# Attention in a fused eight-batch program: another order of small work among the exponentials, and an opening on other engines

**Profiler page.** How to read it: one execution, slowest core, us unless ns; L and a number is a source line. 1 busy time by engine, 2 the same in 40 slices (tenths; PEclk the granted TensorE clock), 3 DMA queues, 4 the chain that set the end, 5 groups by cost and what they waited for, 6 DMA issues and landing times. The chain is left out here.

```text
span 1449.3 us, 20705 instructions
## 1 busy us (share of the span) xinstructions
PE 1046.4 (72%) x6676; PEld 776.7 (54%) x6676; DVE 889.2 (61%) x1950; ACT 529.7 (37%) x1026; POOL 468.9 (32%) x646
## 2 busy tenths in 40 slices
PE   3229999936656551799995565579878888889585
PEld 3219999932322251799995344235444444445254
DVE  5786656525888659565653784545555655656375
ACT  1203333323344310233332232245554544545432
POOL 0436555337776102655542774010110110100000
PEclk9999999977788655899998687789999999999878
DMA  8102222211010020222221111433233233232002
GB/s 275 53 5 61 54 58 52 45 51 37 20 28 15 0 59 0 51 53 56 56 52 41 53 51 52 124 98 120 67 110 121 68 110 110 76 101 80 19 1 58
DMA packets 83428, 92.13 MB, mean 64 GB/s; under 512 B 20480, under 2 KB 53504, under 8 KB 83264
## 3 DMA queue, kind: packets, MB, share of 16 engines
q1 hardware_dynamic: 74240, 72.23, 16.8%
q0 software_dynamic: 9088, 18.63, 5.5%
HBM read 61.19 MB, written 30.67 MB: 63 GB/s over the span
## 5 line engine op out<-in xcount | busy, mean ns | idle before, releaser
L1338 ACT ACTIVATE a_PT<-a_scoret 128x512 f32<-128x512 f32 x320 | 184.3, 601 | 208.0 <-PE a_scoret L1432 107.1
L498 POOL DMA_INDIRECT m_XB<-xs_scratch,m_TOKEN x156 | 198.0, 1269 | 171.7 <-PE m_xp L592 116.4
L1232 DVE TENSOR_REDUCE a_RAW<-a_score 128x4 f32<-128x1024 f32 x128 | 155.3, 1219 | 147.9 <-PE a_score L1422 116.4
L521 DVE TENSOR_TENSOR m_H<-m_up,m_G 128x512 f32<-128x512 f32 x156 | 107.2, 687 | 135.5 <-issue 122.9
L1432 PE MATMUL a_scoret<-a_QPAD,a_K 128*128 128x512 f32 x320 | 158.2, 495 | 34.1 <-ACT a_PT L1338 31.9
L1419 PE MATMUL a_score<-a_KPAD,a_Q 128*128 128x512 f32 x320 | 157.1, 497 | 28.0 <-DMA a_KPAD<-qk_scratch 25.9
L658 POOL DMA_INDIRECT c_GB<-ys_scratch,SLOT x128 | 123.9, 968 | 99.7 <-issue 35.7
L622 PE MATMUL m_yp<-W,m_H 128*128 x1248 | 152.2, 275 | 1.9 <-DVE m_H L521 1.9
L622 PEld LDWEIGHTS m_yp<-W,m_H 128*128 128x128 f32 x1248 | 146.2, 192 | 2.3 <-issue 2.3
L566 ACT ACTIVATE m_G<-m_gp 128x512 f32<-128x512 f32 x156 | 93.2, 598 | 147.0 <-PE m_gp L605 146.2
L508 DVE CAST m_WC<-WS 128x2048 fp32r x78 | 96.8, 1241 | 20.9 <-PE m_up L605 6.1
(11 more groups left out here) (306 smaller groups left out, 2207.2 us busy)
## 6 DMA issues: line engine op xcount, KB each, us to landing
ys_scratch<-m_Y SPq DMA_DIRECT2D x78, 128.0 KB, 1.8
qk_scratch<-a_HI SPq DMA_DIRECT2D x32, 256.0 KB, 3.1
a_Q<-qk_scratch SPq DMA_DIRECT2D x32, 256.0 KB
a_K<-qk_scratch SPq DMA_DIRECT2D x32, 256.0 KB
a_KPAD<-qk_scratch SPq DMA_DIRECT2D x128, 48.0 KB
a_QPAD<-qk_scratch SPq DMA_DIRECT2D x128, 48.0 KB
WS<-in_w_dram SPq DMA_DIRECT2D x2, 2048.0 KB, 12.6
xs_scratch<-m_XN SPq DMA_DIRECT2D x16, 256.0 KB, 2.4
```

Source lines behind the costliest of these rows:

```text
L498: nc.gpsimd.indirect_dma_start(XB[:, i % IN, t, :], None, XS, bass.IndirectOffsetOnAxis(ap=TOKEN[:, at:at + 1], axis=0)).then_inc(rows_in[ ...
L521: nc.vector.tensor_tensor(H[:, i % 2, half, :], up[half][:], G[:, half, :], ALU.mult).then_inc(h_ready, 1)
L1232: nc.vector.tensor_reduce(out.rearrange("p o j -> p (o j)"), read, axis=AX.XY, op=ALU.max).then_inc(max_done, 1)
L1338: nc.scalar.activation(PT[:, s % 2, u, :], scoret[u % 2][:], ACT.Exp, scale=SCALE).then_inc(exp_done, 1)
```

**Old kernel.**

| | us |
|---|---|
| median of 3 runs (lowest, highest) | 1444.79 (1442.81, 1449.39) |
| the profiled execution's own time | 1451.07 |
| its span in the trace | 1449.3 |
| TensorE busy, share of the span | 1046.4, 72% |
| VectorE busy | 889.2, 61% |
| ScalarE busy | 529.7, 37% |
| GpSimd busy | 468.9, 32% |

**Computes.**

```python
def _layernorm(x, axis=-1, eps=1e-05):
    m = jnp.mean(x, axis=axis, keepdims=True)
    v = jnp.var(x, axis=axis, keepdims=True)
    return (x - m) / jnp.sqrt(v + eps)

# x (8, 512, 128), 16 heads of 8
qkv = jnp.einsum('bsm,qhdm->qbhsd', x, W_qkv)
Q, K, V = (qkv[0], qkv[1], qkv[2])
scale = 1.0 / np.sqrt(dk)
scores = jnp.einsum('bhqd,bhkd->bhqk', Q, K)
causal_mask = jnp.triu(jnp.ones((S, S), dtype=bool), k=1)
scores = jnp.where(causal_mask, NEG_INF, scores) * scale
attn = jax.nn.softmax(scores, axis=-1)
ctx = jnp.einsum('bhqk,bhkd->bhqd', attn, V)
concat = jnp.transpose(ctx, (0, 2, 1, 3)).reshape(B, S, H * dk)
return jnp.einsum('bsf,df->bsd', concat, W_o)
# in the layer: x = x + attention(_layernorm(x))
```

**Patch.** The statistics of batch b + 2 move from step g = 2 to g = 1, and its normalisation goes tile by tile ahead of units 6 to 9. SyncE issues the next score operands ahead of the stores of the next batch. The turn of the collected context (`turn_cn`) moves from unit 9 of g = 0 to unit 0 of g = 1, and several projections, copies and low parts move one unit or pair later. At the opening VectorE finishes batch 0's statistics, GpSimd sets V, and ScalarE copies the first high parts and V ahead of the second batch's normalisation.

```diff
@@ -1191,10 +1191,10 @@
                             if s + 1 < STEPS:
                                 load_scoret(s + 1)
                                 move_rows(s + 1)
+                            if s + 3 < STEPS:
+                                load_score(s + 3)
                             if g == 0 and b + 1 < B:
                                 store_qk(b + 1)
-                            if s + 3 < STEPS:
-                                load_score(s + 3)
                         for h in range(2):
                             sp.wait_ge(score_in[h], SCORE_LOADS * STEPS // 2)
                             sp.wait_ge(scoret_in[h], SCORET_LOADS * STEPS // 2)
@@ -1264,10 +1264,8 @@
                             nc.vector.tensor_tensor(xb, misc[:], xb, ALU.add).then_inc(x_done, 1)
 
                         stats(0)
+                        ln.finish(dve, nc.vector, 0, 0)
                         stats(1)
-                        nc.vector.memset(V[:], 0.0).then_inc(zeros_set, 1)
-                        dve.wait_ge(zeros_set, 1)
-                        nc.vector.memset(V[:, :, :, :, DK:DK + 1], 1.0).then_inc(zeros_set, 1)
                         dve.wait_ge(weights_in, 48)
                         dve.wait_ge(w_high, 1)
                         nc.vector.tensor_tensor(WL[:], W[:], WH[:].bitcast(F32), ALU.subtract).then_inc(w_ready, 1)
@@ -1283,18 +1281,18 @@
                         for s in range(STEPS):
                             b, g = s // GROUPS, s % GROUPS
                             for p in range(NP):
-                                if g == 0 and b + 1 < B and p in (1, 2):
-                                    low(b + 1, p - 1, misc[:])
-                                if g == 1 and b > 0 and p == 2:
+                                if g == 0 and b + 1 < B and p in (1, 3):
+                                    low(b + 1, p // 2, misc[:])
+                                if g == 1 and b > 0 and p == 3:
                                     add_out(b - 1)
-                                if g == 2 and b + 2 < B and p == 1:
+                                if g == 1 and b + 2 < B and p == 3:
                                     stats(b + 2)
                                 if g == 3 and b + 2 < B and p == 2:
                                     z_low(b + 2)
-                                if p == 4 and s > 0:
-                                    normalise_ctx(s - 1)
                                 if s + 2 < STEPS:
                                     pair_max(s + 2, p)
+                                if p == 3 and s > 0:
+                                    normalise_ctx(s - 1)
                             if s + 2 < STEPS:
                                 max_rows(s + 2)
                         normalise_ctx(STEPS - 1)
@@ -1305,10 +1303,10 @@
                     def _(act):
                         nc.scalar.preload_act_table_set(LN_EXP)
 
-                        def normalise(b):
+                        def normalise(b, tiles):
                             act.wait_ge(ln.ready, b + 1)
                             some_wait(act, turned, b)
-                            for u in range(TPB):
+                            for u in tiles:
                                 nc.scalar.activation(XN[:, u, :], X[:, b * TPB + u, :], ACT.Identity,
                                                      scale=ln.rstd(b % 2, u), bias=ln.minus(b % 2, u)).then_inc(xn_ready, 1)
 
@@ -1349,28 +1347,28 @@
 
                         act.wait_ge(weights_in, 48)
                         nc.scalar.activation(WH[:], W[:], ACT.Copy).then_inc(w_high, 1)
-                        normalise(0)
+                        normalise(0, range(TPB))
                         z_copy(0)
-                        normalise(1)
                         for w in range(2):
                             high(0, w, score[0][:, w, :])
                         act.wait_ge(zeros_set, 2)
                         v_copy(0, scoret[0][:])
+                        normalise(1, range(TPB))
                         z_copy(1)
                         act.wait_ge(mask_ready, 1)
                         for s in range(STEPS):
                             b, g = s // GROUPS, s % GROUPS
                             for u in range(NT):
-                                if g == 0 and b + 1 < B and u in (1, 4):
-                                    high(b + 1, u // 4, misc[:])
+                                if g == 0 and b + 1 < B and u in (2, 5):
+                                    high(b + 1, u // 5, misc[:])
                                 if u == 4 and s > 0:
                                     ctx_copy(s - 1)
-                                if g == 1 and b > 0 and u == 1:
+                                if g == 1 and b > 0 and u == 2:
                                     cn_copy(b - 1)
-                                if g == 1 and b + 1 < B and u == 3:
+                                if g == 1 and b + 1 < B and u == 4:
                                     v_copy(b + 1, misc[:])
-                                if g == 2 and b + 2 < B and u == 7:
-                                    normalise(b + 2)
+                                if g == 2 and b + 2 < B and u >= 6:
+                                    normalise(b + 2, [u - 6])
                                 if g == 3 and b + 2 < B and u == 2:
                                     z_copy(b + 2)
                                 unit_exp(s, u)
@@ -1379,8 +1377,11 @@
 
                     @block.gpsimd
                     def _(pool):
-                        ln.finish(pool, nc.gpsimd, 0, 0)
                         nc.gpsimd.memset(KPAD[:].bitcast(F32), 0.0).then_inc(keys_zeroed, 1)
+                        nc.gpsimd.memset(V[:], 0.0).then_inc(zeros_set, 1)
+                        pool.wait_ge(zeros_set, 1)
+                        nc.gpsimd.memset(V[:, :, :, :, DK:DK + 1], 1.0).then_inc(zeros_set, 1)
+                        pool.wait_ge(ln.ready, 1)
                         ln.finish(pool, nc.gpsimd, 1, 1)
                         nc.gpsimd.memset(QPAD[:].bitcast(F32), 0.0).then_inc(queries_zeroed, 1)
                         for b in range(2, B):
@@ -1486,25 +1487,25 @@
                         for s in range(STEPS):
                             b, g = s // GROUPS, s % GROUPS
                             for u in range(NT):
-                                if g == 0 and b + 1 < B and u == 0:
+                                if g == 0 and b + 1 < B and u == 1:
                                     some_wait(pe, cn_ready, s - 1)
                                     project(b + 1, QW, misc[:])
-                                if g == 0 and b + 1 < B and u == 3:
+                                if g == 0 and b + 1 < B and u == 4:
                                     pe.wait_ge(lo_ready, 2 * (b + 1) + 1)
                                     project(b + 1, KW, misc[:])
                                 if s > 0 and u == 2:
                                     weigh(s - 1, (0, 1, 2, 3))
-                                if g == 1 and b + 1 < B and u == 2:
+                                if g == 1 and b + 1 < B and u == 3:
                                     some_wait(pe, cnt_ready, b)
                                     pe.wait_ge(lo_ready, 2 * (b + 1) + 2)
                                     values(b + 1, misc)
-                                if g == 1 and b > 0 and u == 4:
+                                if g == 1 and b > 0 and u == 5:
                                     pe.wait_ge(v_ready, min(b + 2, B))
                                     project_out(b - 1)
                                 if g == 3 and b + 2 < B and u == 1:
                                     pe.wait_ge(cn_ready, s - 1)
                                     turn_x(b + 2)
-                                if s > 0 and u == 7:
+                                if s > 0 and u == 8:
                                     if g == 0:
                                         pe.wait_ge(lo_ready, 2 * min(b + 2, B))
                                     elif g == 1:
@@ -1514,7 +1515,7 @@
                                         pe.wait_ge(z_ready, min(b + 3, B))
                                     some_wait(pe, cn_ready, s - 1)
                                     turn_ctx(s - 1)
-                                if g == 0 and b > 0 and u == 9:
+                                if g == 1 and b > 0 and u == 0:
                                     turn_cn(b - 1)
                                 unit_scoret(s, u)
                                 if s + 2 < STEPS:
```

**Forecast.** TensorE was taken to bound the attention's 32 steps: its work plus waits ending last on it. Terms 7 + 26 + 12 + 13 + 9 = 67 us, less about 10 given back, 57 gained: 1388 us, range 1370 to 1411.

**Outcome.** The kernel now needs 4.2% less time.

The changed kernel took 1384.64 us (median of 4 runs, 1383.02 to 1390.69) beside 1444.59 us: a ratio of 0.958, with a 95% interval of 0.9549 to 0.9612, so about 60 us faster. 1388 us had been forecast, 1370 to 1411 us.

The account below looks back on a forecast made before the run.

Parts of the forecast that it names:

- The stall of the normalisation: Third step of six batches: earlier statistics and one tile per exponential remove 26 us of idle and 12 us of slow clock.
- The load order: Steps of the attention: loading score operands ahead of the store takes most of 15.5 us of operand waits, say 13.
- The turn of the context: Steps of the attention: turning CN one step later removes 9.4 us of TensorE's waits, counted as 9.
- The opening: Before the steps: first high parts copied earlier and batch 0's statistics finished on VectorE bring the first load forward about 7 us.
- About 10 us given back: Shorter steps leave less slack for SyncE's serial issues, VectorE's maxima and exponentials mixed with normalisation: about 10 us lost.
- The strongest way to end slower: Stores behind the load make the next operands late in seven batches: 73 us against 57 gained, 1461 us; slower: 0.03.

**Why the forecast was right.**

The forecast was about 57 us faster, and the change made the kernel about 60 us faster (1444.6 to 1384.6 us). The main cause: the 32 steps of the attention became shorter, 424.4 to 361.8 us in the profiles, because TensorE waited 43.4 us less (63.0 to 19.6) and ran at full clock throughout (0.94 to 1.00) instead of falling to half behind its longer waits. No piece of the work in the steps was removed. That the sum came within 4 us is partly luck: by the medians the stall was put about 5 us too high and the opening 4 to 7 us, the load order some 5 us too low.

No single part holds the gain. Moving the next-but-one batch's statistics one step earlier, alone, gained 33 us (1448.3 to 1415.4); everything else without it gained 37 us (1411.3). Of the 37, the load order alone gave 17 to 19 us (12 to 22 by the interval of its ratio), the opening alone 0 to 3 (interval of its ratio: 0.9978 to 1.0), and so some 15 to 20 us are left for the turns, projections and copies moved by a unit (9 to 28 by the intervals). That last part was not run by itself; it is a difference, and it takes for granted that gains add up. The profiles fit it: the kernel with everything but the statistics idled 18.0 us less in the steps than the one with the load order alone (51.2 to 33.2). About half of that is the stall of the normalisation, which was shorter there: TensorE's waits for exponentials came to 21.7 instead of 31.2 us. The same waiting goes when the statistics start early. About as much again, 9.4 us, is the wait of the turn of CN.

Step by step:

- **The stall of the normalisation: right in mechanism, a little too large.** The forecast was 6 x 4.3 us of idle and 2 us of slow clock each, 38 us. Statistics early alone gained 33 us. In its profile the steps had 19.6 us less idle time (63.0 to 43.4) and 13.3 us less busy time (361.4 to 348.1), so the slow clock was priced about right and the idle time too high: 8.6 us of waits for exponentials stayed, and 4 us came back as waits for score operands (25.9 to 30.1 us; 33.9 with the tiles spread as well). The chain takes 7.5 us from VectorE to GpSimd, so only an earlier start could hide it. Spreading the four tiles, which the forecast joined to this, added nothing that could be measured: 1415.3 us with it, 1415.4 us without.
- **The load order: right, at 13 us probably somewhat too small.** Alone it gained 17 to 19 us, 12 to 22 by the interval. The operand waits that it took away came to 12.5 us (15.5 to 3.0). The wait of 4.65 us in the first batch, and waits of 2.15 and 3.25 us each behind a turn's 1.34, were followed by a clock of 0.50 in the kernel before; the forecast had put slow clock only on the normalisation's stall.
- **The turn of the context: right about the wait; its size is open.** 9 us were forecast for the one wait for CN, and that wait fell from 9.4 to 0.7 us. By the difference above the whole group of turns, projections and copies is worth 15 to 20 us, but the intervals leave 9 to 28, so it is not shown that 9 was too small. The projection of Q behind CN (2.4 us in six batches) and an exponential wait of 0.53 us in each batch stood beside it in the trace of the kernel before and were not in the sum; with the 9.4 us the three come to 15 us.
- **The opening: the mis-sized term.** The first load was to come 7 us earlier; the first score came 3.1 us earlier (31.4 to 28.3 us after the attention's first instruction), and the opening alone gained 0 to 3 us. With it alone the first exponential came 4.2 us earlier, but the steps took 2.8 us longer (424.4 to 427.2). Its two halves differ in the traces, though they were not run apart. The first high part, now copied ahead of the second normalisation, came 16.0 instead of 19.8 us after the first instruction. But finishing the statistics on VectorE took 9.0 us where GpSimd had taken 7.3: four small operations ended only with GpSimd's set of KPAD (2.25 us instead of 0.17), and another only with its set of V (3.05 us instead of 0.17). With both sets moved behind the finish the chain took 4.2 us. That kernel took 1383.2 us in one run. It ran on a chip on which the kernel before took 1448.3 instead of 1444.6 us; by its ratio of 0.958 the kernel after would have taken about 1387 us there (an estimate), so a gain of up to 4 us is neither shown nor excluded. In the traces its lead of 3.7 us at the first exponential was gone by the last. A lead at the opening is thus no measure of the end. Part of where it went shows: TensorE was busy 2.8 us longer in the steps, at a mean clock of 0.99, with falls to 0.50 at 951 and 1231 us, behind operand waits of 2.86 and 2.54 us. The kernel without the lead has neither fall. Why these waits were longer was not settled.
- **About 10 us given back: right in size, only in part for the reasons given.** The parts add up to 70 us (33 + 37) and the whole gives 60. The statistics were worth 33 us on the kernel before, but only 24 us as the last part added (0.9745 against 0.958, of 1448.3). One reason the forecast did not have: with the rest in place the stalls that are left last 1.09 to 3.85 us instead of 4.3, not all are followed by a slow clock, and so part of the gain was counted twice. The other it had, as too little slack for SyncE's transfers: the waits for score operands in the steps came to 4.4 us with all but the statistics and to 9.9 us with everything. Of its other two reasons little shows: TensorE waited 2.6 us for VectorE's maxima after (1.8 before) and 2.4 us for exponentials.
- **The strongest way to end slower did not happen.** Later stores were to make the next batch's operands late at a price of up to 73 us. With the load order alone, all operand waits behind the opening came to 3.0 us, so moving the stores behind the loads did not make the next batch's operands late.

**What to carry to other kernels.**

A wait in a software pipeline is removed by starting its producer a step earlier, and the time of the whole producing chain (here 7.5 us over two engines) says how much earlier; cutting the consumer into smaller pieces changed nothing measurable once it no longer waited. When several waits of one engine are removed together, price each by its idle time and by the slow clock behind it, take off what two parts remove together and what the next wait in line will keep (here a seventh of the sum), and look among the small waits too: those of 0.4 to 1.3 us that come back in every batch came to 15 us here, though what they are worth was not run by itself. On a queue that issues in program order, put what is needed next ahead of what only has to be written (17 to 19 us here).

**What the runs showed of the hardware.**

An operation of 128x4 elements on VectorE took 3.05 us while GpSimd was setting a tile, and 0.17 us in the kernel in which the sets came later. Of the small operations it concerned the tensor-scalar ones only: the four tensor-scalar operations that began at 886.37 to 886.59 us ended at 888.6, with GpSimd's first set (885.09 + 3.51), and the next at 892.1, with its second (888.54 + 3.56), while two tensor-tensor operations of the same size, within the second set, took 0.16 us. A cast of 128x1152 took 3.03 us beside the sets and 0.76 us away from them. The set that began 0.68 us before the cast's end took 4.12 us instead of 3.56, so GpSimd seems to have waited in turn. The Trainium skill, "SBUF — State Buffer", section "Who interferes with whom", says that VectorE and GpSimd share one pair of ports, that copies, casts and tensor-scalar operations can take both of VectorE's pairs, and that the later one then blocks for the whole instruction. This case's traces agree, in the numbers just given.

The granted clock showed two levels, 1.00 and 0.50. The length of an idle stretch alone did not tell whether it fell: in the kernel with all of the change but the early statistics and the spread tiles it fell to 0.50 behind idle stretches of 3.75 and 3.26 us and stayed at 1.00 behind one of 3.47 us. What decides between them was not tried. The Trainium skill, "TensorE: Matmul & The Clock Gate", Part 1, says that the clock follows how busy the engine has been recently and lists a half-rate and a full-rate state; this one-core program's windows agree, with values in between only where a change lies inside the window.
